# The first attention's keys, values, queries and scores: from three fp16 products to one fp32 product

### What is the reference?

```python
q = _split_heads(decoder_input @ Wq + bq)
k = _split_heads(encoder_output @ Wk + bk)
v = _split_heads(encoder_output @ Wv + bv)
score = jnp.einsum('bhqd,bhkd->bhqk', q, k) / jnp.sqrt(jnp.float32(K))
score = score * mask
score = jnp.where(score == 0, jnp.float32(-1000000000.0), score)
align = jax.nn.softmax(score, axis=-1)
ctx = jnp.einsum('bhqk,bhkd->bhqd', align, v)
...
return ctx @ Wo + bo
```

### What does the change do?

The low and high parts of contexts, key, value and query weights, keys, transposed tokens and queries go. TensorE reads the fp32 values themselves, one product in place of three; scales by 64 that belonged to the splits go with them, and the value bias is added by an fp32 product. `kbd` keeps its size in bytes (one fp32 part in place of two fp16 parts) and is written in half as many instructions. The projection (`o_parts`, `wo`) keeps its fp16 splits, and its bias stays on GpSimd. Keys and values of the later batches move one step later in the pipeline.

```diff
-    SCALE = 0.25 / (WS * WS)
+    SCALE = 0.25
-    SPREAD_MID = tuple(range(SC, SC + 2 * KC))
-    SPREAD_LATE = tuple(range(SC + 2 * KC, SC + 6 * KC))
+    SPREAD_MID = tuple(range(SC + 1, SC + 1 + KC))
+    SPREAD_LATE = tuple(range(SC + 1 + KC, SC + 1 + 3 * KC))
...
# TensorE: keys
-                def keys(c, h):
-                    for k in range(KC):
-                        for i, (a, b) in enumerate(PASSES):
-                            last = nc.tensor.matmul(ps[:, k_bank[c][h], :], wkv[:, 0, a, k, P * h:P * (h + 1)],
-                                                    ctx_parts[:, b, k, key_cols(c)],
-                                                    start=(k == 0 and i == 0), stop=(k == KC - 1 and i == 2))
+                def keys(c):
+                    for h in range(KC):
+                        for k in range(KC):
+                            last = nc.tensor.matmul(ps[:, k_bank[c][h], :], w_kv[:, 0, k, P * h:P * (h + 1)], ctx_t[:, k, key_cols(c)],
+                                                    start=(k == 0), stop=(k == KC - 1))
...
# TensorE: scores
-                        for i, (a, b) in enumerate(PASSES):
-                            for e in range(2):
-                                rows, cols = slice(GROUP * e, GROUP * (e + 1)), slice(HPG * KEYS * m, HPG * KEYS * (m + 1))
-                                last = nc.tensor.matmul(ps[:, 1 + e, cols], q_parts[rows, u % 2, a, m, P * t:P * (t + 1)],
-                                                        keys_of[rows, b, batch, m], start=(i == 0), stop=(i == 2))
+                        for e in range(2):
+                            rows, cols = slice(GROUP * e, GROUP * (e + 1)), slice(HPG * KEYS * m, HPG * KEYS * (m + 1))
+                            last = nc.tensor.matmul(ps[:, 1 + e, cols], q_rows[rows, u % 2, m, P * t:P * (t + 1)],
+                                                    keys_of[rows, batch, m], start=True, stop=True)
...
# TensorE: queries
                         for m in range(KC):
                             for k in range(KC):
-                                for i, (a, b) in enumerate(PASSES):
-                                    last = nc.tensor.matmul(ps_q[:, m], wq[:, a, k, P * m:P * (m + 1)], h_parts[:, u % 2, b, k],
-                                                            start=(k == 0 and i == 0), stop=(k == KC - 1 and i == 2))
+                                last = nc.tensor.matmul(ps_q[:, m], wq[:, k, P * m:P * (m + 1)], h_rows[:, u % 2, k],
+                                                        start=(k == 0), stop=(k == KC - 1))
...
# TensorE: later keys and values, one step later
-                    if n == 3:
-                        pe.wait_ge(s["ctx_lo"], 2)
-                        keys(1, 0)
-                        keys(1, 1)
+                    if n == SC:
+                        pe.wait_ge(ctx_loaded[1], 16)
+                        keys(1)
                         values(1)
-                    if n == SC:
-                        pe.wait_ge(s["k_lo"], 2 * KC)
+                    if n == PT:
+                        pe.wait_ge(s["k_kept"], 2 * KC)
                         values(2)
                         values(3)
...
# ScalarE: the block-diagonal keys
-                def spread(part, h, batches, heads):
+                def spread(h, batches, heads):
                     for head in heads:
-                        last = nc.scalar.activation(kbd[:, part, batches, h, head, :],
-                                                    k_parts[:, part, h].rearrange("p (b k) -> p b k", k=KEYS)[:, batches], ACT.Copy,
-                                                    scale=g.head_col[:, head:head + 1])
+                        last = nc.scalar.activation(kbd[:, batches, h, head, :], k_rows[:, h].rearrange("p (b k) -> p b k", k=KEYS)[:, batches],
+                                                    ACT.Copy, scale=g.head_col[:, head:head + 1])
...
# VectorE: in every step
-                    if live(n, QP):
-                        u = n - QP
-                        dve.wait_ge(s["q_hi"], u + 1)
-                        for m in range(KC):
-                            last = nc.vector.scalar_tensor_tensor(q_parts[:, u % 2, 1, m], ps_q[:, m], g.query_bias[:, m:m + 1],
-                                                                  q_parts[:, u % 2, 0, m], ALU.add, ALU.subtract)
-                        last.then_inc(s["q_lo"], 1)
-                    if live(n, HT):
-                        u = n - HT
-                        dve.wait_ge(s["h_hi"], u + 1)
-                        nc.vector.tensor_tensor(h_parts[:, u % 2, 1], ps_h[:, :, :], h_parts[:, u % 2, 0], ALU.subtract).then_inc(s["h_lo"], 1)
```

More of the change, by code:

```diff
@@ L174, in first_attention @@
 def first_attention(nc, g, io, kbd, spare, wq, wo):
-    HT, QP, SC, PT, OT, OUT = 1, 2, 4, 5, 6, 8
-    SCALE = 0.25 / (WS * WS)
-    SHARP = -ABSENT
+    HT, QP, SC, PT, OT = 1, 2, 4, 5, 6
+    OUT = 8
+    SCALE = 0.25
     PAIR = 2
@@ L193, in first_attention @@
     BN_AT = {2: 4, 3: 4, 4: 8, 5: 7, 6: 7, 7: 7, 8: 7, 9: 6, 10: 6}
-    SPREAD_MID = tuple(range(SC, SC + 2 * KC))
-    SPREAD_LATE = tuple(range(SC + 2 * KC, SC + 6 * KC))
-    keys_of = kbd.rearrange("p a b m h k -> p a b m (h k)")
-    late = Region(spare.words[:, spare.at:])
+    SPREAD_MID = tuple(range(SC + 1, SC + 1 + KC))
+    SPREAD_LATE = tuple(range(SC + 1 + KC, SC + 1 + 3 * KC))
+    keys_of = kbd.rearrange("p b m h k -> p b m (h k)")
     ctx_t = spare.take(F32, KC, B * KEYS)
[L199 to L203, removed]
+    w_kv = spare.take(F32, 2, KC, D)
+    w_o = spare.take(F32, KC, D)
+    o_parts = spare.take(F16, 2, 2, KC, COLS)
+    heads_out = spare.take(F32, 2, KC, COLS)
     inverse = spare.take(F32, KC, COLS)
-    targets = [wkv[:, 0], wkv[:, 1], wq, wo]
     with Stage(nc, "first") as st:
@@ L208, in first_attention @@
         ones_pair = st.sb("ones_pair", [P, 2 * HD], F32)
[L209 removed]
+        k_rows = st.sb("k_rows", [P, KC, B * KEYS], F32)
         key_bias = st.sb("key_bias", [P, KC], F32)
[L211 removed]
+        value_ones = st.sb("value_ones", [32, KEYS], F32)
+        value_bias = st.sb("value_bias", [32, D], F32)
         bias = st.sb("bias", [P, D], F32)
@@ L226, in first_attention @@
         s = {k: st.sem(k) for k in (
-            "tables", "head_tables", "cleared", "value_bias",
-            "ctx_hi", "ctx_lo", "w_hi", "w_lo", "k_product", "k_hi", "k_lo", "kbd", "kbd_early_lo", "v_product", "v_stored",
-            "stat_steps", "stats", "normed", "h_t", "h_hi", "h_lo", "q", "q_hi", "q_lo", "scores", "masked", "fill",
+            "tables", "head_tables", "cleared", "k_product", "k_kept", "kbd", "kbd_early", "v_product", "v_stored",
+            "stat_steps", "stats", "normed", "h_t", "h_kept", "q", "q_kept", "scores", "masked", "fill",
             "biased",
-            "filled", "max", "shifted", "exp", "p_t", "p_t_out", "av", "log", "recip", "heads", "o_hi", "o_lo",
-            "projected", "residual", "stored")}
+            "w_hi", "w_lo", "o_hi", "o_lo",
+            "min", "shifted", "exp", "p_t", "p_t_out", "av", "log", "recip", "heads", "projected", "residual", "stored")}
         ps = g.psum
@@ L304, in _ @@
                                         channel_multiplier=-1).then_inc(s["tables"], 1)
+                nc.gpsimd.memset(value_bias[:, :], 0.0).then_inc(s["cleared"], 1)
+                pool.wait_ge(s["cleared"], 1)
+                nc.gpsimd.memset(value_ones[:, :], 1.0).then_inc(s["cleared"], 1)
                 nc.gpsimd.memset(g.ones_rows[:, :], 1.0).then_inc(s["cleared"], 1)
-                nc.gpsimd.memset(g.bias_rows[:, :, :], 0.0).then_inc(s["cleared"], 1)
                 nc.gpsimd.memset(parity[:, :], 0.0).then_inc(s["cleared"], 1)
                 nc.gpsimd.memset(ones_pair[:, :], 0.0).then_inc(s["cleared"], 1)
-                pool.wait_ge(s["cleared"], 4)
+                pool.wait_ge(s["cleared"], 5)
                 for e in range(2):
                     rows = slice(KEYS * e, KEYS * (e + 1))
-                    nc.gpsimd.memset(parity[rows, e:e + 1], 1.0 / WS).then_inc(s["cleared"], 1)
+                    nc.gpsimd.memset(parity[rows, e:e + 1], 1.0).then_inc(s["cleared"], 1)
                     nc.gpsimd.memset(ones_pair[rows, HD * e:HD * (e + 1)], 1.0).then_inc(s["cleared"], 1)
-                pool.wait_ge(s["cleared"], 8)
+                pool.wait_ge(s["cleared"], 9)
                 pool.wait_ge(loaded["bias"], 16)
                 for n in range(SC, N + OT):
-                    for t in range(PAIR):
-                        if live(n, SC):
-                            u = n - SC
+                    if live(n, SC):
+                        u = n - SC
+                        for t in range(PAIR):
                             v = probs[:, u % 2, t]
-                            pool.wait_ge(s["max"], PAIR * u + t + 1)
```

(135 more changed lines are left out.)

73 lines of the change are left out of this document (29 added, 44 removed).

### What did one profiled run look like?

One profiled execution on the slowest core, in us unless ns is written; L12 is line 12 of the kernel. 1 busy time (PEld: TensorE's weight loads), 2 busy tenths in 40 slices (PEclk: granted clock), 3 DMA queues, 4 the chain that ended last, 5 costly groups with the idle time before them and its releaser, 6 DMA issues. The chain is left out here.

```text
span 971.6 us, 15484 instructions; the slowest of 8 cores (961.1 to 971.6 us)
## 1 busy us (share of the span) xinstructions
PE 694.2 (71%) x5672; PEld 448.0 (46%) x5672; DVE 819.6 (84%) x1335; ACT 595.8 (61%) x894; POOL 342.8 (35%) x251
## 2 busy tenths in 40 slices
PE   2856768878788887742666666628945895899994
PEld 0634546556565665531322222225434583465562
DVE  5877999999999999949999999964778665788885
ACT  3567667777777777542968898855752543343341
POOL 1225425556656665539999000020006011000000
PEclk8977979999999999985979999968967797999998
DMA  7800000000000000014212000000032000111101
GB/s 216 236 6 4 7 6 7 29 28 7 7 9 7 7 7 4 2 39 151 92 66 79 19 1 0 1 22 1 1 115 69 1 1 1 33 38 62 50 1 44
DMA packets 36789, 35.83 MB, mean 37 GB/s; under 512 B 12258, under 2 KB 33124, under 8 KB 36708
## 3 DMA queue, kind: packets, MB, share of 16 engines
q1 hardware_dynamic: 35970, 34.24, 11.5%
q0 software_dynamic: 192, 0.52, 0.2%
q10 hardware_dynamic: 546, 0.00, 0.0%
HBM read 24.28 MB, written 10.49 MB: 36 GB/s over the span
## 5 line engine op out<-in xcount | busy, mean ns | idle before, releaser
L322 POOL TENSOR_TENSOR first_probs<-first_row_max,first_probs 128x1024 f32<-128x1024 f32 x64 | 120.4, 1903 | 202.8 <-DVE first_row_max L655 202.8
L1013 PE MATMUL psum<-w_gu,ffn_in_h 128*128 128x512 f16 x384 | 98.9, 397 | 60.1 <-ACT ffn_in_h L1099 43.4
L385 PE MATMUL psum<-ident,first_probs 128*128 128x128 f32 x512 | 72.2, 287 | 55.0 <-ACT first_probs_t L516 52.9
L1109 ACT ACTIVATE ffn_x<-psum 128x1536 f16<-128x1536 f32 x64 | 94.5, 1477 | 25.3 <-DVE ffn_in_fold L1241 22.1
L520 ACT ACTIVATE first_probs<-first_probs 128x1024 f32<-128x1024 f32 x64 | 67.3, 1060 | 56.5 <-POOL first_probs L322 56.3
L1726 PE MATMUL psum<-res 128*128 128x512 f16 x408 | 96.5, 388 | 1.5 <-DVE wide L2050 1.5
L648 DVE SCALAR_TENSOR_TENSOR first_probs<-first_probs 128x1024 f32<-128x1024 f32 x64 | 89.5, 1399 | 2.2
L385 PEld LDWEIGHTS psum<-ident,first_probs 128*128 128x128 f32 x512 | 59.5, 147 | 65.3 <-issue 61.6
L1013 PEld LDWEIGHTS psum<-w_gu,ffn_in_h 128*128 128x128 f16 x384 | 34.1, 101 | 116.4 <-ACT ffn_in_h L1099 50.7
L645 DVE SCALAR_TENSOR_TENSOR first_probs<-psum,first_mask 128x1024 f32<-128x1024 f32 x64 | 77.6, 1212 | 8.6 <-PE psum L371 8.5
L516 ACT COPY first_probs_t<-psum 128x512 f32<-128x512 f32 x128 | 68.7, 583 | 23.6 <-PE psum L385 23.5
(11 more groups left out here) (308 smaller groups left out, 1540.4 us busy)
## 6 DMA issues: line engine op xcount, KB each, us to landing
res<-x SPq DMA_DIRECT2D x16, 512.0 KB, 9.9
h_spill<-res SPq DMA_DIRECT2D x32, 256.0 KB, 2.1
res<-expert_cols SPq DMA_DIRECT2D x17, 384.0 KB, 3.2
first_mask<-mask SPq DMA_DIRECT2D x32, 64.0 KB, 2.0
wide<-ctx_T SPq DMA_DIRECT2D x2, 512.0 KB, 5.6
x_spill<-res SPq DMA_DIRECT2D x2, 512.0 KB, 2.9
wide<-x_spill SPq DMA_DIRECT2D x2, 512.0 KB, 7.2
out<-wide SPq DMA_DIRECT2D x8, 128.0 KB, 1.9
```

The costliest lines, as they stand in the source:

```text
L322: nc.gpsimd.tensor_tensor(v, bc(row_max[:, u % 2, t], 2, KEYS), v, ALU.subtract).then_inc(s["shifted"], 1)
L385: last = nc.tensor.transpose(ps_p[:, a], pair, g.ident32[:, :])
L1013: last = nc.tensor.matmul(g.psum[:, 3 * j + b, :], h16[:, n % 2, k, j, :], w_gu[:, 0, k, S * b:S * (b + 1)], start=(k == 0), stop=(k == KC ...
L1109: nc.scalar.activation(x[:, n % 2, j, GATE:UP + 1, :].rearrange("p m n -> p (m n)"), banks, ACT.Abs, scale=1.0 / WS)
```

### How long did it take before?

| what | value |
|---|---|
| time, median of 3 runs | 973.86 us (973.07 to 975.17) |
| profiled execution, its own time | 973.4 us |
| its span on the slowest core | 971.6 us |
| TensorE matmul busy | 694.2 us (71%) |
| VectorE busy | 819.6 us (84%) |
| ScalarE busy | 595.8 us (61%) |
| GpSimd busy | 342.8 us (35%) |
| mean granted TensorE clock, cores | 0.894 to 0.910 |

### Did it help?

Change in run time: -0.42%.

The changed kernel takes 0.9958 of the time of the one before (95% interval 0.9941 to 0.9975): medians of 970.86 us against 973.06 us over 20 executions each, and about 4 us by the ratio. Six of the 20 executions of the changed kernel, of 981 to 1009 us, ran in a slower state of some cores and are left out of the ratio; none of the kernel before did. The profiled execution took 965.5 us against 973.4 us. The prediction said 952 us, between 935 and 976, and that 22 us would go: the direction came in, the size did not.

The account below looks back on a forecast made before the run. VectorE looked like the limit, with a loop through TensorE just behind it. Gains of 3 + 8 + 9, less 2, plus 4 make 22 us: 952 us predicted, between 935 and 976; faster 0.8, within 0.2% 0.05, slower 0.15.

Parts of the forecast that it names:

- VectorE's relief of 1.55 us a settled step: First attention, settled steps: VectorE loses 1.55 us of work, but a loop behind it holds the step at 10.68 us.
- The loop's growth: Two-step loop through TensorE: 0.73 us of slack, 0.54 us added for longer queries and scores, giving 10.68 us a step.
- fp32 scores of the two row halves run side by side: TensorE's scores in the first attention: two pairs side by side, a tile's scores 0.94 us instead of 0.83.
- the rival: Scores not side by side: TensorE needs about 1.9 us more a step, kernel about 995 us; slower given 0.15.
- The settled steps keep about 3 us: First attention, 20 settled steps: each gains only 0.1 to 0.2 us, about 3 us together.
- Half of the late spreads: First twelve steps: half of ScalarE's 0.71 us key spreads go, 11 us of ScalarE, 8 us counted on the path.
- VectorE's 1.55 us counts in six early steps, 9 us: First twelve steps, where statistics load VectorE: its relief shortens about six steps, 9 us together.
- 8 + 9 - 2 + 4: Early steps and filling: 8 us spreads, 9 us VectorE, less some 2 us for TensorE at half clock, 4 us filling.
- The filling becomes 4 us shorter: Four filling steps: each loses 1.55 us of latency less 0.4 us for TensorE, about 4 us together.

### Why was the prediction right in direction and wrong in size?

The main cause of the measured outcome: the change removed 1.55 us of VectorE's work from each step and gave none of it to the step, as a loop through TensorE grew by just what it had to spare; it lost 3.0 us in the early steps, mostly by computing keys and values later; and it won 9.7 us in the 24 settled steps, nearly all of it because TensorE, with shorter waits, kept its full clock. The kernel before with its query products merely computed a second time in TensorE's wait, VectorE's work untouched, took 963.37 us, 0.9907 of the time, against 0.9958 for the change itself. That the kernel became faster, as forecast, was luck: the mean span over the cores fell by 7.2 us, and the clock's part of it, which the prediction did not hold, is 8 to 9 us. Without it the change would have lost 1 to 2 us, by this estimate.

- **VectorE's relief of 1.55 us a settled step stays off the path: right.** The prediction said that a loop over two steps (minima, GpSimd, ScalarE, transposes, queries, weighing, scores, mask) stood 0.73 us behind VectorE and would take the step to 10.68 us. The step is 10.77 us before and after. With the query products moved out of the loop into a wait of TensorE the changed kernel's step fell to 10.38 us in the mean and the kernel to 956.05 us; the same move in the kernel before left the step at 10.77 us.
- **The loop's growth: mis-sized.** The prediction added 0.54 us for queries and scores. Queries grew from 1.47 to 1.89 us and a tile's scores from 0.83 to 1.14 us, 0.73 us together, which eats the slack of 0.73 us whole. The miss is in the scores, which were put at 0.94 us from fp32 products four side by side. It is small, 0.1 us a step; the sum's own 10.68 us would have been 2 us over its 20 steps, not the 3 it took.
- **fp32 scores of the two row halves run side by side: right, the rival did not come.** One after the other, four products of 0.43 us would take over 1.7 us; a tile takes 1.14 us. The Trainium skill (FP8 and Floating Point Precision, TensorE Precision Notes) counts four passes through the array for true fp32; the trace agrees: twelve fp16 query products start their successor after 1.31 us, 0.11 us each, four fp32 ones after 1.73 us, 0.43 us each.
- **The settled steps keep about 3 us: wrong, they gained 9.7 us, by a cause that the sum did not hold.** The prediction took the step from a single one of 10.77 us. The kernel before also had steps of 12.0 to 12.6 us, six in the settled stretch on every core, in which the granted clock averaged 0.86 to 0.89 after TensorE had waited 1.96 to 3.19 us, though not after every such wait; they cost about 9 us over 10.77. In the changed kernel TensorE waits 1.26 us at that place and the clock stays at 2.4 GHz.
- **Half of the late spreads (ScalarE writing the keys of the later batches) is worth 8 us: wrong.** At full clock they lay in ScalarE's slack. In the kernel before the step from 144.7 to 155.5 us lasts 10.77 us with this in it, just as the later steps without:

```profile
151.72 1.32 ACT L496 ACTIVATE wide<-first_k_parts,head_col 128x512 f16<-128x512 f16 x2
```

  What they cost was the clock: behind the wait of 3.19 us that they made, the steps of 12.5 us came. With the query products computed twice and all the spreads in place these steps took 10.87 us. The size was misread as well: the sixteen late spreads are busy 10.6 us together, so that half of them is 5.3 us and not 11.

- **VectorE's 1.55 us counts in six early steps, 9 us: wrong, and this term failed most.** Steps 4 to 10 became 3.0 us longer in all. Step 4 went from 15.1 to 17.7 us and step 5 from 15.4 to 18.1 us on the slowest cores, as TensorE now computes the later keys and values there; VectorE waited up to 7.99 us for scores behind them. The prediction named the move in no term. It put 19 of its 22 us into the filling and the early steps together (8 + 9 - 2 + 4), and these lost 2.2 us: 7.7 us of the miss is the move, the other 13.5 us are terms that were too large. With keys and values back at their old place the same steps took 93.9 us instead of 104.6 (101.6 before), so the fp32 change without the move does win there: 5.5 us on before, counting the filling. Part of the rest is VectorE's own. In step 10 it makes the statistics of 40 tiles; before, the first of these small instructions took

```profile
132.92 0.29 DVE L142 TENSOR_TENSOR mean<-stats 128x40 f32<-128x40 f32 x1
...
133.08 1.28 POOL L331 TENSOR_TENSOR res<-res,first_bias 128x512 f32<-128x512 f32 x1
133.14 1.30 DVE L143 TENSOR_TENSOR shift<-stats 128x40 f32<-128x40 f32 x1
134.37 0.22 DVE L144 TENSOR_TENSOR var<-stats 128x40 f32<-128x40 f32 x1
```

and after, where VectorE comes to them while GpSimd is in its subtraction and then in its next two operations,

```profile
132.15 3.76 POOL L323 TENSOR_TENSOR first_probs<-first_row_min,first_probs 128x1024 f32<-128x1024 f32 x2 [6.25 <-DVE first_row_min L610]
...
135.20 0.80 DVE L142 TENSOR_TENSOR mean<-stats 128x40 f32<-128x40 f32 x1
135.87 1.17 POOL L327 TENSOR_TENSOR wide<-wide 128x512 f16<-128x512 f32 x1
...
135.92 1.21 DVE L143 TENSOR_TENSOR shift<-stats 128x40 f32<-128x40 f32 x1
...
136.99 1.27 POOL L332 TENSOR_TENSOR res<-res,first_bias 128x512 f32<-128x512 f32 x1
137.05 1.30 DVE L144 TENSOR_TENSOR var<-stats 128x40 f32<-128x40 f32 x1
```

  That is 3.31 us for 1.81, and the step lasts 18.00 us against 17.74 without the work that was removed. Each of the four stretched instructions (1.30 us before; 0.80, 1.21 and 1.30 after) ends 0.08 to 0.09 us behind the end of the GpSimd instruction that it overlaps. That GpSimd is what stretches them is read from these times and was not tried by a run.
- **The filling becomes 4 us shorter: wrong.** The first minima come 0.8 us earlier in the mean, with 5 to 6.5 us between the cores of one execution. The fp32 products of the first steps run at half clock, the first queries 3.78 us where the fp16 ones took 2.74, and values of one group 5.4 us for 2.5.
- **The slowest core.** The prediction had one time for all cores. In single executions of the changed kernel one or two cores fall about 12 us behind the others at a lower clock. Over all executions that the ratio uses, mean spans fell by 6.6 us and the kernel's time only by about 4.

### What carries over to other kernels?

When work leaves the busiest engine, add up the next loop as exactly as the engine: here 0.42 + 0.31 us of longer products cancelled 1.55 us of relief, and moving a product out of the loop into a wait, at no cost, was worth more than the whole change (it took the changed kernel from 0.9958 to 0.9817 of the time before). Read several steps before taking one as the period; steps of two lengths with two granted clocks, as here, show that a wait of TensorE has a second price. And cost every move of a block in a pipeline by the step that it lands in, even if it looks like housekeeping.

### What did the runs show of the hardware that was not expected?

- More TensorE work made a kernel faster: twelve repeated products a step, with VectorE's load the same, took 973 to 963 us. It is not busy time alone, since the mere move of the products, with TensorE busy 8.7 of 10.8 us, cured the falls as well.
- In steps 11 to 31 of all six traced kernels, on all their cores, every fall of the clock came behind a wait of TensorE of 1.96 to 3.20 us, six of them on each core of the kernel before, in every second or fourth step. The wait had ended 0.04 to 1.37 us before the fall. Waits of up to 1.56 us in the changed kernel, and of up to 1.78 us in the kernel before with its queries early or twice, were followed by none, and neither were most of those of 1.96 us.
- With keys and values at their old place the changed program settled into two patterns on the eight cores of one chip: 10.77 us in every step with the clock at 1.00 on six cores, and 9.99 alternating with 12.0 us (clock 1.00) or 13.15 us (clock 0.87 to 0.89) on two.
- Small VectorE instructions of about 0.2 us took 0.8 to 1.3 us when they met a running GpSimd instruction, and each ended 0.08 to 0.09 us behind its end.
